# A sparse layer whose slot table is zeroed during the norm before it, and whose down product gives results with slots on partitions

**Profile.** How to read it: one execution, slowest core, us unless ns; L and a number is a source line. 1 busy time by engine, 2 the same in 40 slices (tenths; PEclk the granted TensorE clock), 3 DMA queues, 4 the chain that set the end, 5 groups by cost and what they waited for, 6 DMA issues and landing times. The chain is left out here.

```text
span 3163.0 us, 43653 instructions
## 1 busy us (share of the span) xinstructions
PE 2625.5 (83%) x15621; PEld 968.3 (31%) x15621; DVE 2361.1 (75%) x2857; ACT 1894.3 (60%) x3264; POOL 1453.6 (46%) x2030
## 2 busy tenths in 40 slices
PE   7799999996588589999999429678777786998776
PEld 3122222222256322222222218223222332333222
DVE  6899999985255499999997622679999975446578
ACT  3599999994132379999999105655555541115443
POOL 4666666640654466666662047047777740000000
PEclk9699999998888789999999659879999998999898
DMA  4111111116233301111111321200000000000000
GB/s 123 45 26 28 27 29 26 29 36 119 49 94 101 110 19 26 27 30 27 26 29 40 95 70 35 88 28 21 7 7 14 7 1 0 0 0 12 0 1 27
DMA packets 160320, 117.14 MB, mean 37 GB/s; under 512 B 65301, under 2 KB 138901, under 8 KB 159856
## 3 DMA queue, kind: packets, MB, share of 16 engines
q1 hardware_dynamic: 123312, 75.29, 9.4%
q0 software_dynamic: 36800, 39.15, 4.6%
HBM read 64.26 MB, written 45.67 MB: 35 GB/s over the span
## 5 line engine op out<-in xcount | busy, mean ns | idle before, releaser
L774 DVE TENSOR_REDUCE a_att_mx<-a_att_s 128x2 f32<-128x1024 f32 x960 | 1119.2, 1218 | 90.1 <-PE a_att_s L649 87.9
L753 ACT ACTIVATE a_att_pt<-a_att_st 128x512 f32<-128x512 f32 x2048 | 1085.1, 604 | 74.2 <-PE a_att_st L678 58.8
L678 PE MATMUL a_att_st<-a_qst,a_kst 50*128 50x512 bf16 x2048 | 650.5, 386 | 5.4 <-ACT a_att_pt L753 2.0
L649 PE MATMUL a_att_s<-a_kst,a_qst 48*128 48x512 bf16 x2048 | 585.3, 396 | 61.5 <-PEq L312 32.0
L665 PE MATMUL a_att_av<-a_att_pt,a_att_vst 128*32 128x256 f32 (+1 forms) x7168 | 629.4, 423 | 8.4
L2341 POOL TENSOR_TENSOR g_xn<-m2s_hs,m2s_cb 128x1024 f32<-128x1024 f32 x128 | 300.9, 2357 | 119.0 <-DVE m2s_hs L2308 65.5
L678 PEld LDWEIGHTS a_att_st<-a_qst,a_kst 50*128 50x128 bf16 x2048 | 152.4, 94 | 547.3 <-ACT a_att_pt L753 455.7
L2308 DVE TENSOR_TENSOR_SCAN m2s_hs<-m2s_da,m2s_bps 128x1024 f32<-128x1024 f32 x128 | 292.7, 2287 | 4.4
L530 POOL TENSOR_TENSOR g_area<-g_area 128x512 f32<-128x512 f32 (+3 forms) x256 | 177.8, 695 | 144.2 <-ACT g_area L744 129.1
L665 PEld LDWEIGHTS a_att_av<-a_att_pt,a_att_vst 128*32 128x32 f32 x7168 | 143.3, 108 | 328.7 <-ACT a_att_pt L753 199.2
L2224 PE MATMUL m2s_yps<-g_xn,g_ident 128*128 128x512 f32 x512 | 243.0, 597 | 0.9
(11 more groups left out here) (474 smaller groups left out, 3883.1 us busy)
## 6 DMA issues: line engine op xcount, KB each, us to landing
a_qst<-a_qstk POOLq DMA_DIRECT2D x124, 64.0 KB, 2.3
a_kst<-a_kstk POOLq DMA_DIRECT2D x124, 64.0 KB, 2.4
f_xs<-f_sent SPq DMA_DIRECT2D x20, 396.0 KB, 3.9
a_qstk<-a_qkv_part SPq DMA_DIRECT2D x16, 384.0 KB, 3.4
f_sent<-f0r_zero SPq DMA_DIRECT2D x1, 5148.0 KB, 21.6
a_kstk<-a_qkv_part SPq DMA_DIRECT2D x32, 128.0 KB
a_kstk<-a_qkv_part SPq DMA_DIRECT2D x16, 256.0 KB
g_xn<-a_att_oev SPq DMA_DIRECT2D x256, 16.0 KB
```

The lines of the kernel that those rows point to most:

```text
L649: mm = pe.matmul(s1[:, cut % 2, h, :], qst[u][64 * h:64 * h + SPECIAL, qt * P:(qt + 1) * P], kst[u][64 * h:64 * h + SPECIAL, kh * CH:(kh + ...
L678: pe.matmul(st[:, e % 3, :], kst[u][64 * h:64 * h + STACK, kt * P:(kt + 1) * P], qst[u][64 * h:64 * h + STACK, half * CH:(half + 1) * CH], ...
L753: act.activation(pt[:, e % 16, :], st[:, e % 3, :], ACT.Exp, scale=scale).then_inc(exp_done, 1)
L774: dve.tensor_reduce(mx[:, par, 2 * cut:2 * cut + 2], s1[:, cut % 2, :, :], AX.X, ALU.max).then_inc(s1_used, 1)
```

**Starting point.**

| | before |
|---|---|
| median of 3 runs | 3194.35 us (3192.1 to 3198.84) |
| the profiled execution | 3164.65 us, span 3163.0 us |
| norm ahead of the layer, from its first memset to the routing's | 740.77 to 759.14 us |
| clear of the slot table, 5148 KB, issue to landing | 21.6 us |
| tails, 156 KB, issue to landing | 15.8 us |
| scatter of token rows | 798.3 to 877.9 us, 64 instructions |
| block loop, first and last turn on TensorE | 883.7 to 1002.0 us |
| 900 to 1000 us: busy PE, DVE, ACT, POOL | 99.85, 74.63, 44.44, 65.00 us |
| granted TensorE clock in 900 to 1000 us | 1.00 |
| starts of one product of the loop (L1372) in two neighbouring blocks | 941.95 and 944.89 us |

**Task.**

```python
logits = xf @ gate_w.T                                   # xf: 4096 x 128, normalised
topk_logits, topk_idx = jax.lax.top_k(logits, 2)
topk_w = jax.nn.softmax(topk_logits)
comb = zeros((N, E)).at[arange(N)[:, None], topk_idx].add(topk_w)
for e in range(8):
    g = xf @ wg[e].T                                     # 192 wide
    u = xf @ wu[e].T
    y = silu(g) * u @ w_down[e].T
    out = out + comb[:, e:e + 1] * y
shared = silu(xf @ sg_gate.T) * (xf @ sg_up.T) @ sg_down.T
return (shared + out)
```

**Modification.** The DMA that zeroes the slot table is issued by SyncE at the start of the norm stage, ahead of the weight loads, and the routing stage waits for its semaphore before it writes the tails. In the block loop `down` takes the hidden activations as the stationary operand and the expert's down weights as the moving one, for each half of 128 slots, so that the result lies with slots on partitions; `turn_y` and the copy ahead of it are gone, the result `rp` has two buffers, and the loop is one pass shorter.

```diff
             @block.sync
             def _(sp):
+                if blank is not None:
+                    sp.wait_ge(blank.zeroed, 1)
+                    sp.dma_start(blank.by_row, blank.zero[:, :].unsqueeze(1).to_broadcast([P, PICK_SLOTS // P, PICK_WIDE])
+                                 ).then_inc(blank.cleared, 16)
                 for weights in ahead:
                     weights.load(sp)
...
                 pool.memset(mean_w[:, :], 1.0 / (k * P)).then_inc(w_ready, 1)
+                if blank is not None:
+                    pool.memset(blank.zero[:, :], 0.0).then_inc(blank.zeroed, 1)
...
-                sent = picked.sent.rearrange("(i p) d -> p i d", p=P)
-                sp.wait_ge(zeroed, 1)
-                sp.dma_start(sent, zero[:, :].unsqueeze(1).to_broadcast([P, n_rows, PICK_WIDE])).then_inc(cleared, 16)
-                sp.wait_ge(cleared, 16)
+                sp.wait_ge(picked.cleared, 16)
                 sp.wait_ge(numbered, 1)
-                sp.dma_start(sent[:, :, P:PICK_WIDE], tail[:, :, :]).then_inc(cleared, 16)
-                sp.wait_ge(cleared, 32)
+                sp.dma_start(picked.by_row[:, :, P:PICK_WIDE], tail[:, :, :]).then_inc(told, 16)
+                sp.wait_ge(told, 16)
...
-        yp, rp = s.ps("yp", [P, PICK_BLOCK]), s.ps("rp", [P, PICK_BLOCK])
+        rp = s.ps("rp", [P, 2, CH])
...
                 def down(i):
-                    if i >= 1:
-                        pe.wait_ge(y_copied, i)
-                    pe.wait_ge(h_done, 2 * i + 1)
-                    pe.matmul(yp[:, :], wb[:, i % ring, 3 * P:4 * P], h1[:, i % 2, 0:PICK_BLOCK], start=True, stop=False)
+                    if i >= 2:
+                        pe.wait_ge(r_copied, wide * (i - 1))
                     pe.wait_ge(h_done, 2 * i + 2)
-                    pe.matmul(yp[:, :], wb[0:64, i % ring, 4 * P:5 * P], h3[:, i % 2, :], start=False, stop=True).then_inc(y_ready, 1)
-
-                def turn_y(i):
-                    pe.wait_ge(y_copied, i + 1)
-                    if i >= 1:
-                        pe.wait_ge(r_copied, wide * i)
                     for j in range(wide):
-                        mm = pe.transpose(rp[:, j * P:(j + 1) * P], y[:, i % 2, j * P:(j + 1) * P], g.ident[:, :])
-                    mm.then_inc(r_turned, 1)
+                        rows = rp[:, i % 2, j * P:(j + 1) * P]
+                        pe.matmul(rows, h1[:, i % 2, j * P:(j + 1) * P], wb[:, i % ring, 3 * P:4 * P], start=True, stop=False)
+                        mm = pe.matmul(rows, h3[:, i % 2, j * P:(j + 1) * P], wb[0:64, i % ring, 4 * P:5 * P], start=False, stop=True)
+                    mm.then_inc(y_ready, 1)
...
-                for i in range(PICK_BLOCKS + 2):
+                for i in range(PICK_BLOCKS + 1):
...
-                    if 1 <= i <= PICK_BLOCKS:
+                    if i >= 1:
                         down(i - 1)
-                    if i >= 2:
-                        turn_y(i - 2)
...
-                def take_y(i):
-                    dve.wait_ge(y_ready, i + 1)
-                    if i >= 2:
-                        dve.wait_ge(r_turned, i - 1)
-                    dve.tensor_copy(y[:, i % 2, :], yp[:, :]).then_inc(y_copied, 1)
-
                 def take_rows(i):
-                    dve.wait_ge(r_turned, i + 1)
+                    dve.wait_ge(y_ready, i + 1)
...
-            norm_stage(nc, g, "n1", ahead=(glu0,))
             with ExitStack() as kept:
-                picked = Picked(nc, kept)
+                picked = Picked(nc, kept, ctx)
+                norm_stage(nc, g, "n1", ahead=(glu0,), blank=picked)
                 pick_stage(nc, g, "f0r", gate0, picked)
```

More of the change, by code:

```diff
@@ L135, in _, with norm_stage @@
                 dve.wait_ge(copied, NCH)
-def norm_stage(nc, g, name, src=None, dst=None, ahead=(), gain=None):
+def norm_stage(nc, g, name, src=None, dst=None, ahead=(), gain=None, blank=None):
     src, dst = src or [g.xT[:, :]], dst or [g.xn[:, :]]
@@ L1105, with __init__ @@
 class Picked:
-    def __init__(self, nc, ctx):
+    def __init__(self, nc, ctx, whole):
         make = lambda n, shape, dt=F32: ctx.enter_context(nc.sbuf_tensor("f0_" + n, shape, dt))
@@ L1113, in __init__ @@
         self.ends, self.block_k = make("ends", [P, 8]), make("block_k", [P, PICK_BLOCKS])
+        self.zero = make("zero", [P, PICK_WIDE])
+        self.zeroed, self.cleared = (whole.enter_context(nc.semaphore("f0_" + n)) for n in ("zeroed", "cleared"))
         self.sent = nc.dram_tensor("f0_sent", [PICK_SLOTS, PICK_WIDE], F32, kind="Internal").ap()
+        self.by_row = self.sent.rearrange("(i p) d -> p i d", p=P)
         self.back = nc.dram_tensor("f0_back", [2 * TOK + PICK_SLOTS, P], F32, kind="Internal").ap()
@@ L1129, in pick_stage @@
         place = s.sb("place", [P, 2 * NT])
-        zero, tail = s.sb("zero", [P, PICK_WIDE]), s.sb("tail", [P, n_rows, 4])
+        tail = s.sb("tail", [P, n_rows, 4])
         serial, number = s.sb("serial", [P, n_rows]), s.sb("number", [P, n_rows])
@@ L1139, in pick_stage @@
         diff_ready, exp_ready, oh_ready, sums_ready = (s.sem(x) for x in ("diff_ready", "exp_ready", "oh_ready", "sums_ready"))
-        zeroed, numbered, own_ready, cleared = (s.sem(x) for x in ("zeroed", "numbered", "own_ready", "cleared"))
+        zeroed, numbered, own_ready, told = (s.sem(x) for x in ("zeroed", "numbered", "own_ready", "told"))
         by_tile = lambda ps: ps[:, :].rearrange("p (t e) -> p t e", e=e)
@@ L1144, in _ @@
             def _(pool):
-                pool.memset(zero[:, :], 0.0).then_inc(zeroed, 1)
                 pool.wait_ge(w.here, w.all)
@@ L1192, in _ @@
                 link(dve.tensor_tensor(number[:, :], number[:, :], pre_ps[:, 0:1].to_broadcast([P, n_rows]), ALU.add))
-                dve.wait_ge(zeroed, 3)
+                dve.wait_ge(zeroed, 2)
                 dve.tensor_scalar(tail[:, :, 0], number[:, :], float(2 * TOK), None, ALU.add).then_inc(numbered, 1)
@@ L1282, in pick_glu_stage @@
         wb = s.sb("wb", [P, ring, per_expert])
-        xt, y, yr = s.sb("xt", [P, 2, PICK_BLOCK]), s.sb("y", [P, 2, PICK_BLOCK]), s.sb("yr", [P, 3, wide, P])
+        xt, yr = s.sb("xt", [P, 2, PICK_BLOCK]), s.sb("yr", [P, 3, wide, P])
         sg1, sg3 = s.sb("sg1", [P, 2, CH]), s.sb("sg3", [64, 2, PICK_BLOCK])
@@ L1294, in pick_glu_stage @@
         x_turned, x_copied, z_ready, silu_done = (s.sem(x) for x in ("x_turned", "x_copied", "z_ready", "silu_done"))
-        h_done, y_ready, y_copied, r_turned, r_copied = (
-            s.sem(x) for x in ("h_done", "y_ready", "y_copied", "r_turned", "r_copied"))
+        h_done, y_ready, r_copied = s.sem("h_done"), s.sem("y_ready"), s.sem("r_copied")
         got_here, o_turned, o_added = [s.sem(f"got_here{c}") for c in range(NCH // 2)], s.sem("o_turned"), s.sem("o_added")
@@ L1492, in gate, with take_rows @@
                                       ALU.mult).then_inc(h_done, 1)
-                def take_y(i):
+                def take_rows(i):
                     dve.wait_ge(y_ready, i + 1)
-                    if i >= 2:
-                        dve.wait_ge(r_turned, i - 1)
-                    dve.tensor_copy(y[:, i % 2, :], yp[:, :]).then_inc(y_copied, 1)
-                def take_rows(i):
-                    dve.wait_ge(r_turned, i + 1)
                     dve.wait_ge(tails_taken, 2 * (i // 3 + 1))
@@ L1505, in take_rows @@
                     for j in range(wide):
-                        dve.tensor_scalar(yr[:, i % 3, j, :], rp[:, j * P:(j + 1) * P],
+                        dve.tensor_scalar(yr[:, i % 3, j, :], rp[:, i % 2, j * P:(j + 1) * P],
                                           weight[:, wide * i + j:wide * i + j + 1], None, ALU.mult).then_inc(r_copied, 1)
@@ L1517, in _ @@
                         gate(i)
[L1518 to L1521, removed]
+                    if i >= 1:
+                        take_rows(i - 1)
                 banks = [za[:, 0, :], za[:, 1, :], zb[:, 0, :], zb[:, 1, :]]
```

**Predicted.** TensorE was taken to bound the block loop, and every engine to wait for routing's end. Clear: no gain, at most 1 us lost; loop +7 us, less 1 us of shorter drain: sum +6 us, 3200 us, range 3181 to 3209.

**After the run.** The edit hardly moved the run time (-0.17%).

The changed kernel takes 3188.32 us in the median of 11 runs (3183.07 to 3194.75), the kernel before 3192.93 us (3188.05 to 3198.84, 11 runs). The ratio is 0.9983, with a 95% interval of 0.9975 to 0.9992: faster by about 5 us. The forecast was 6 us slower.

A forecast was written before the change was run, and what follows sets the result against it.

The forecast's parts named there:

- a block takes 2.94 us before the change, with TensorE as the bound: Loop over 39 blocks, kernel before: 2.94 us a block, TensorE busy 99.85 of 100 us between 900 and 1000.
- the changed loop takes 0.19 us a block more: Block loop: shorter products +0.06, two transposes removed -0.22, four height changes +0.35; 7 us in all.
- The cost of alternating between stationary operands of 128 and 64 rows: Block loop on TensorE: weight load 0.33 us late, about 0.18 us lost per change; twice a block before, four times after.
- The forecast's rival: Block loop: semaphore waits, not height, cost the weight prefetch; about 2.5 us a block, 3180 us; chance of faster 0.27.
- the earlier clear brings no gain: End of routing: SyncE free near 773 instead of 753.8, cast ends near 797; no gain, at most 1 us of loss.
- The strongest way to a faster kernel: Block loop: prefetch lost to semaphore waits, not height; about 2.5 us a block, 3180 us; chance of faster 0.27.

**Why the prediction was wrong.**

**The main cause of the outcome.** The change gains about 5 us because it slows TensorE's pace in the loop over the 39 blocks from 2.94 to 3.13 us a block, and the slower pace keeps bursts of GpSimd's scatters away for most of the loop. GpSimd needs 2.53 us for the two scatters of a block. In a second trace of the kernel before, whose time is near its median, these bursts begin 29 us into the loop: six scatters back to back, time and again. TensorE's signals to VectorE and ScalarE come up to 3.4 us late there, these engines start late for it, and three blocks take 10.03 us in place of 8.82. At 3.13 us GpSimd pauses 0.92 us before each pair, and the bursts come only in about the last quarter of the loop. From the loop's first transpose to GpSimd's last scatter it is 134.3 us in that second trace and 128.8 us in the changed kernel; the other stretches of the layer differ by 0.4 to 1.3 us.

That the slower pace alone is enough was shown by slowing TensorE in another way: the loop of before, with nothing changed but two transposes done twice, 0.22 us of useless work a block, runs at 3.16 us without bursts until its last 8 us and gives a ratio of 0.9984, as good as the change's 0.9983. And the changed loop made faster on TensorE, with all stationary operands at 128 rows (2.41 us a block between bursts), has bursts almost throughout and a ratio of 0.9990. Not separated is whether the changed order also bears bursts better: its late bursts hardly delay TensorE (one step of 3.48 us), where one in the loop before costs 1.2 us.

**The step that failed: a block takes 2.94 us before the change, with TensorE as the bound.** It was read from a trace of an execution of 3164.65 us, while the median of the same kernel was 3194.35 us. Both numbers stand in the table of before, and the 30 us between them were not asked after. In the second trace, with a span of 3194.5 us, the loop takes 3.23 us a block on average, TensorE is busy for 9.13 of 10 us, and the scatter's stretch ahead of the loop is 109.2 us long where it was 86.2. So over 38 steps the change took off 0.13 us each (3.23 to 3.10), about 5 us, where 0.19 us more was forecast. That the measured time still lies in the forecast's range of 3181 to 3209 us is luck.

**The forecast that the changed loop takes 0.19 us a block more** was right as to TensorE's own work: 3.13 us. The cost of alternating between stationary operands of 128 and 64 rows was confirmed: with all four at 128 rows a block fell by 0.72 us, four times the 0.18 us that was read from the trace. The forecast's rival, that semaphore waits and not the height delay the weight loads, falls with it, since the waits were the same. The Trainium skill, in "TensorE: Matmul & The Clock Gate", section "The mechanism", says that a weight load is pulled ahead of running matmuls when it goes to a row group that doesn't conflict or to the background weight buffer, and further down that it overlaps only when the row group differs. This case's rows agree with the background buffer (0.22 us from product to product among equals of 128 rows) and not with the second sentence: overlap was lost where the height differed (0.41 us). The measurement decides here.

**The forecast that the earlier clear brings no gain, as SyncE is held behind it,** was right. SyncE was free at 769.96 us, forecast near 773; the cast of the slots now ends the stage, and the stretch from the norm's start to the scatter's stage is 55.8 us against 57.1 in the second trace of before. With the clear moved alone the ratio was 1.0003 (0.9993 to 1.0014).

**The strongest way to a faster kernel was said to be a loop of 2.5 us a block.** The kernel did get faster, but in no such way: with the stationary operands padded to 128 rows TensorE did run blocks at 2.41 us, and the kernel was no faster than with 3.13.

**What stays open.** Why TensorE's signals come late while GpSimd issues scatters was not found; VectorE's and ScalarE's own signals do not. That GpSimd's pauses matter is shown: with 0.33 us of memset after each pair of scatters the kernel before got 20 us faster (ratio 0.9937), 16.6 us of it beside the scatter of the token rows, though TensorE's signals were still late at times (up to 18.3 us there). Nor is 2.94 us a block enough to bring the bursts on: the one execution of 3164.65 us ran its loop at that pace, with the token rows' scatters at the same spacing, and had none of these waits. No run shows what set it apart.

**What to carry to other kernels.**

Compare a trace's own time with the median before a single duration is taken from it: a loop read from an execution 28 us faster than the median had another bound than the kernel usually has. Where one engine's long run of DMA issues stands beside a tight chain of the other engines, look for a cycle of bursts (equal gaps every few blocks, idle time with no releaser), and try an even pace or small pauses before making any engine faster. Stationary operands of different heights in alternation cost 0.18 us each time here; a short operand padded to full height took TensorE no longer than a full one (0.22 us a product).

**What the runs showed of the hardware that was not expected.**

- While GpSimd issued indirect scatters (0.96 us each, 0.30 apart), TensorE's semaphore updates came late in seven of eight traces: a copy started 1.9 us after the end of the product that it waited for, and beside the run of 64 scatters updates came up to 25.5 us late and single waits lasted up to 31.7 us. The updates of VectorE and ScalarE stood within 0.03 us of their instructions' ends.
- With a gap of 0.94 us before most pairs of scatters, in place of the bursts' 0.30 (the loop of before with its transposes doubled), the loop ran at an even 3.16 us, and TensorE's updates were at most 1.0 us late.
- SyncE was held 17.14 us at the first weight load behind a clear of 5148 KB, and the next stage's first memset came 32.6 us after the norm's first, where it had been 18.4.
